# An attention walk over graph edges: double pairs instead of pairs, four of eight pairs kept in DRAM, and another order on TensorE

## The chip, the core and the metric

The kernel runs on one core of a Trainium2 chip. The metric is the time of one execution on the device in microseconds (us), lower is better.

## What is computed

The program is four stages on 6250 nodes with 256 features: graph attention (four heads) over 200,000 edges sorted by destination, a mixture-of-experts layer, a graph convolution of two layers with batch normalisation, and a second mixture of experts. The change touches the attention alone:

```python
feat = (h @ W).reshape(N, H, D)                      # N = 6250, H = 4, D = 64
el = jnp.einsum('nhd,hd->nh', feat, attn_l)
er = jnp.einsum('nhd,hd->nh', feat, attn_r)
e = jax.nn.leaky_relu(el[src] + er[dst], NEG_SLOPE)  # one score per edge and head
ex = jnp.exp(e - emax[dst])
denom = jax.ops.segment_sum(ex, dst, num_segments=N)
msg = feat[src] * (ex / denom[dst])[..., None]
rst = jax.ops.segment_sum(msg, dst, num_segments=N)
```

## The kernel before, in words

Edges are taken in blocks of 256, nodes in 49 tiles of 128. A *pair* is one block of edges together with one tile of destination nodes; there are 832 pairs, walked in `STEPS` = 104 steps of `UN` = 8. A table in DRAM (`table0`) holds one row of 264 floats for each source node: 256 features and 8 score terms.

**What one pair costs** (function and its engine, lines of the profile):
- `fetch` (GpSimd, L683): two indirect DMAs gather 2 x 128 rows of the table into `got`, one for each half of the block. 264 KB a pair.
- `make_onehot` (DVE, L743): the destination of each edge, compared with 0 to 127, gives a one-hot matrix, 128 x 256.
- `turn` (TensorE, L821): two bf16 matmuls transpose it into PSUM (`banks_t`, two banks in turn).
- `copy_onehot` (ScalarE, L722): brings the transposed one-hot into SBUF (`onehot_t`, four buffers).
- `spread` (TensorE, L832): six small matmuls, of 8 columns each, hand the destination's score term to every edge (`banks_e`). Their right side is addressed by the tile's number, by register arithmetic (FUSED_REGOPS).
- `score_sum`, `score_max`, `score_clamp` (DVE, L757, L761, L768): three small operations on the scores.
- `weights` (ScalarE, L726): the exponential.
- `messages` (DVE, L772): 512 features of each partition times the weights, into `msg`.
- `add_up` (TensorE, L843): two float32 matmuls with 261 columns sum the messages of each destination (`banks_a`); in the profile they are four passes.
- `collect` (DVE, L784): adds the result to the destination tile's accumulator in SBUF.

**The order** is written out by hand. Each engine runs its own loop over the steps (`steps`), with eight pairs written out in the body, and all meet by counting semaphores. In slot u of a step TensorE does add_up(u), turn(u+4), spread(u+3). DVE does score_sum(u+2), messages(u+1), score_max(u+2), collect(u), score_clamp(u+2), make_onehot of the next step. ScalarE does weights(u+1), copy_onehot(u+3). At the start of each step TensorE and DVE read the tile numbers of the step into registers (`tiles_of`, from `tpack3` and `tpack`).

**Kept pairs.** GpSimd doesn't gather all of a step's pairs during the walk. Of the eight, three (`KEPT` = 0, 3, 6; 312 in all) are gathered ahead, while the other engines still fill a table of counts for the later graph convolution (L589 to L651, "the fill"). They go from `got` to a DRAM buffer, `edge_rows`, by a store of SP (`keep_sp`, L705), and come back in the walk by one plain DMA of SP (`walk_sp`, L714). The other five (`LIVE`) are gathered by GpSimd in the walk, each as soon as messages of the same slot, one step before, have read the buffer. All stores of kept pairs have to land before GpSimd gathers the first live pair of a slot and before SP loads the first kept one. TensorE and DVE can start the walk once the fill is done.

Of the kernel before, what the change touches and what calls it, by code (L numbers as in the profile page):

```python
# [17 lines left out]
I32 = mybir.dt.int32  # L18
# [7 lines left out]
P = 128  # L26
D = 256
# [19 lines left out]
KEPT = (0, 3, 6)  # L47
LIVE = tuple(u for u in range(UN) if u not in KEPT)
NKEPT = len(KEPT) * STEPS
assert NKEPT % UN == 0  # L50
PCH = math.ceil(PAIRS / P)
# [76 lines left out]
def build(nc, x, src, dst, g0_w, g0_al, g0_ar, g0_bias, f0_gw, f0_gb, f0_w1, f0_b1, f0_w2, f0_b2,  # L128
# [17 lines left out]
    with ExitStack() as ctx:  # L146
# [110 lines left out]
        tpack3 = sb("tpack3", [1, PAIRS // 4], I32)  # L257
# [80 lines left out]
        def count_plan():  # L338
# [190 lines left out]
            def attend():  # L529
# [126 lines left out]
                s_g = [sem(f"{tag}_g{u}") for u in range(UN)]  # L656
                s_ld = [sem(f"{tag}_ld{u}") for u in range(UN)]
                s_st = [sem(f"{tag}_st{u}") for u in range(UN)]
                KROUNDS = NKEPT // UN
                zt = small[:, :].rearrange("p (u j h) -> p u j h", u=RB, j=2)  # L660
                banks_t = [psum[u % 2][:, 0:EB] for u in range(UN)]
                banks_e = [psum[2 + u % 2][:, 0:16].rearrange("p (j h) -> p j h", j=2) for u in range(UN)]
                banks_a = [psum[4 + u % RB] for u in range(UN)]

                def final(i):
                    return isinstance(i, int) and i == STEPS - 1

# [13 lines left out]
                def fetch(pool, u, pair):  # L681
                        for j in range(2):
                            pool.indirect_dma_start(out=got[:, u, j, :], out_offset=None, in_=table0,  # L683
                                                    in_offset=bass.IndirectOffsetOnAxis(
                                                        ap=src_sb[:, 2 * pair + j:2 * pair + j + 1], axis=0)
                                                    ).then_inc(s_g[u], 16)

                def fetch_edges(pool):
                        for n in range(NKEPT):
                            i, u = divmod(n, UN)  # L690
                            wait(pool, s_st[u], 16 * i)
                            fetch(pool, u, n)
                        for i in range(STEPS):
                            for u in LIVE:
                                if i:
                                    pool.wait_ge(s_m, UN * (i - 1) + u + 1)
                                else:
                                    pool.wait_ge(s_st[u], 16 * KROUNDS)
                                fetch(pool, u, pair_of(i, u))

                def keep_sp(sp):
                        for n in range(NKEPT):
                            i, u = divmod(n, UN)
                            sp.wait_ge(s_g[u], 32 * (i + 1))
                            sp.dma_start(edge_rows[n * EB:(n + 1) * EB, :].rearrange("(j p) d -> p j d", p=P),  # L705
                                         got[:, u, :, :]).then_inc(s_st[u], 16)
                        for u in range(UN):
                            sp.wait_ge(s_st[u], 16 * KROUNDS)

                def walk_sp(sp):  # L710
                        def load(i, u):

                            wait(sp, s_m, UN * (i - 1) + u + 1)
                            sp.dma_start(got[:, u, :, :], edge_rows[bass.ds(pair_of(i, u) * EB, EB), :].rearrange(  # L714
                                "(j p) d -> p j d", p=P)).then_inc(s_ld[u], 16)

                        rolled(sp, STEPS, lambda i: [load(i, u) for u in KEPT])

                def walk_act(act):
                        def copy_onehot(i, u):  # L720
                            act.wait_ge(s_t, UN * i + u + 1)
                            act.copy(onehot_t[:, u % RB, :, :].rearrange("p j n -> p (j n)"), banks_t[u]).then_inc(s_ht, 1)  # L722

                        def weights(i, u):
                            act.wait_ge(s_z, UN * i + u + 1)
                            act.activation(msg[:, u % RB, :, D:GW], zt[:, u % RB, :, 0:4], ACT.Exp).then_inc(s_w, 1)  # L726

                        for u in range(3):
                            copy_onehot(0, u)
                        weights(0, 0)  # L730

                        def body(i):
                            for u in range(UN):
                                if u + 1 < UN or not final(i):
                                    weights(i + (u + 1) // UN, (u + 1) % UN)
                                if u + 3 < UN or not final(i):
                                    copy_onehot(i + (u + 3) // UN, (u + 3) % UN)
                        steps(act, body)

                def walk_dve(dve):  # L740
                        def make_onehot(i, u):
                            c = 2 * pair_of(i, u)
                            dve.tensor_tensor(onehot[:, u, :, :], iota_n[:, :].unsqueeze(1).broadcast_to([P, 2, P]),  # L743
                                              dst_sb[:, bass.ds(c, 2)].unsqueeze(2).broadcast_to([P, 2, P]),
                                              ALU.is_equal).then_inc(s_oh, 1)

                        def score_sum(i, u):


                            dve.wait_ge(s_b, UN * i + u + 1)  # L750
                            if u in KEPT:
                                dve.wait_ge(s_ld[u], 16 * (i + 1))
                            else:
                                dve.wait_ge(s_g[u], 32 * (KROUNDS + i + 1))

                            wait(dve, s_w, UN * i + u - RB + 1)
                            dve.tensor_tensor(zt[:, u % RB, :, :], got[:, u, :, D:AW], banks_e[u], ALU.add).then_inc(s_c, 1)  # L757

                        def score_max(i, u):
                            dve.wait_ge(s_c, 2 * (UN * i + u) + 1)  # L760
                            dve.tensor_tensor(zt[:, u % RB, :, 0:4], zt[:, u % RB, :, 0:4], zt[:, u % RB, :, 4:8],  # L761
                                              ALU.max).then_inc(s_c, 1)

                        def score_clamp(i, u):

                            z = zt[:, u % RB, :, 0:4]
                            dve.wait_ge(s_c, 2 * (UN * i + u) + 2)
                            dve.tensor_scalar(z, z, 0.0, None, ALU.min).then_inc(s_z, 1)  # L768

                        def messages(i, u):  # L770
                            dve.wait_ge(s_w, UN * i + u + 1)
                            dve.tensor_tensor(  # L772
                                msg[:, u % RB, :, 0:D].rearrange("p j (h d) -> p j h d", h=HEADS),
                                got[:, u, :, 0:D].rearrange("p j (h d) -> p j h d", h=HEADS),
                                msg[:, u % RB, :, D:GW].unsqueeze(3).broadcast_to([P, 2, HEADS, HD]),
                                ALU.mult).then_inc(s_m, 1)

                        def collect(i, u, t):
                            n = UN * i + u
                            dve.wait_ge(s_a, n + 1)  # L780

                            wait(dve, s_acc, n)
                            cell = arena[:, bass.ds(t * AW, mw)]
                            dve.tensor_tensor(cell, cell, banks_a[u][:, 0:mw], ALU.add).then_inc(s_acc, 1)  # L784

                        dve.memset(msg[:, :, :, GW:AW], 1.0).then_inc(s_one, 1)
                        for u in range(UN):
                            make_onehot(0, u)
                        for u in range(2):
                            score_sum(0, u)  # L790
                            score_max(0, u)
                            score_clamp(0, u)
# [3 lines left out]
                        def body(i):  # L796
                            tile = tiles_of(dve, i, mybir.EngineType.DVE, tpack)
                            for u in range(UN):

                                two = (u + 2 < UN or not final(i)) and (i + (u + 2) // UN, (u + 2) % UN)  # L800
                                one = (u + 1 < UN or not final(i)) and (i + (u + 1) // UN, (u + 1) % UN)
# [12 lines left out]

                def walk_pe(pe):
                        def turn(i, u):
                            pe.wait_ge(s_oh, UN * i + u + 1)

                            wait(pe, s_ht, UN * i + u - 1)
                            for j in range(2):  # L820
                                last = pe.matmul(banks_t[u][:, j * P:(j + 1) * P], onehot16[:, u, j, :, 1], ident16[:, :],  # L821
# [1444 lines left out]
```

## Time and profile before

| | |
|---|---|
| time, median of 3 runs | 6419.37 us (6413.82 to 6493.2) |
| the profiled execution's own time | 6423.61 us |
| its span (first to last instruction) | 6421.9 us |
| mean granted clock of TensorE | 0.906 |
| TensorE busy, matmuls / weight loads | 81% / 66% of the span |
| DVE / ScalarE / GpSimd busy | 54% / 27% / 35% |

The profile is of one execution. Times in it count from the start of the span. PE is TensorE's matmuls and PEld its weight loads; POOL is GpSimd; ACT is ScalarE; SP issues DMAs. Engines with a q (PEldq) are their sequencers, which do register work. A timeline row is the start, the duration, engine, line and operation, how many of the same were merged into one row (x4), and in brackets the idle time of the engine before it and what ended it. Durations of instructions that follow each other overlap, so the price of one is better read from start to start. The end of a matmul is modelled. The gathers begin at about 258 us, the fill is done shortly before 1315 us, and the walk follows it until 2737 us.

### The profile page before, as it was taken

To read this page: it belongs to the slowest core of one execution; us is meant where nothing else is said; L and a number is where in the kernel's file an instruction comes from. 1 tells how busy PE (TensorE), PEld (TensorE's weight loads), DVE (VectorE), ACT (ScalarE), POOL (GpSimd) and SP (SyncE) were. 2 spreads that over 40 slices of the span, in tenths; PEclk is the share of its full clock that TensorE was granted. 3 is DMA by queue.
4 is the path that set the end of the run, shared out by engine and by line. 5 is a ranking of instruction groups with operands and counts; after the bars stand their busy time and mean duration, and the time that the engine had idled before them with its cause. 6 is when DMAs were issued, how large, how long until landed. Compare 5 with 4: busy or idle time off the path is not lost. (4 is left out here: it accounts for less than half of the span.)

```text
span 6421.9 us, 130539 instructions
## 1 busy us (share of the span) xinstructions
PE 5179.9 (81%) x37484; PEld 4265.7 (66%) x37485; DVE 3480.3 (54%) x10473; ACT 1724.0 (27%) x4193; POOL 2270.0 (35%) x2057
## 2 busy tenths in 40 slices
PE   2566655579999999937985999996999995399997
PEld 1443322257776776737974888885788884399997
DVE  6798766689999999974545111116111115422222
ACT  0335666632222222232324000002000001333332
POOL 1577777167777777712220000000000000622221
PEclk9898777789999999958998999997999997599998
DMA  4378888345555555534652444440222223466665
GB/s 127 119 224 269 281 280 293 143 143 158 158 159 158 158 158 159 155 117 152 181 155 75 156 150 156 163 156 2 101 92 97 93 96 103 157 182 182 180 180 166
DMA packets 448601, 1001.51 MB, mean 156 GB/s; under 512 B 56758, under 2 KB 314157, under 8 KB 428812
## 3 DMA queue, kind: packets, MB, share of 16 engines
q1 hardware_dynamic: 329116, 650.63, 31.3%
q0 software_dynamic: 112144, 268.88, 15.6%
q10 hardware_dynamic: 7200, 80.28, 3.2%
q8 instruction: 69, 1.13, 0.1%
q14 instruction: 72, 0.59, 0.0%
HBM read 713.64 MB, written 295.09 MB: 157 GB/s over the span
## 5 line engine op out<-in xcount | busy, mean ns | idle before, releaser
L683 POOL DMA_INDIRECT arena<-table,arena x1664 | 1803.0, 1084 | 678.2 <-issue 493.0
L1261 PE MATMUL banks<-arena 128*128 128x256 bf16 x14700 | 1626.3, 273 | 25.8 <-DMA arena<-counts 25.8
L1261 PEld LDWEIGHTS banks<-arena 128*128 128x128 f16 x14700 | 1440.9, 98 | 207.3 <-DMA arena<-counts 26.6
L843 PE MATMUL banks<-arena 128*128 128x261 f32 x3328 | 972.5, 416 | 109.5 <-DVE arena L784 105.3
L1880 POOL DMA_INDIRECT expert_in<-arena,slot x147 | 147.4, 1003 | 2285.2 <-DVEq L1821 2242.5
L617 PE MATMUL banks<-arena 128*128 128x392 bf16 x2368 | 608.2, 410 | 408.7 <-ACT banks L645 210.9
L617 PEld LDWEIGHTS banks<-arena 128*128 128x128 bf16 x2368 | 338.7, 149 | 677.6 <-issue 636.0
L1315 DVE TENSOR_TENSOR rings<-rings,banks 128x256 f32<-128x256 f32 x98 | 41.3, 421 | 1347.8 <-PE banks L1253 1347.8
L843 PEld LDWEIGHTS banks<-arena 128*128 128x128 f32 x3328 | 582.0, 195 | 178.3 <-DVE arena L784 113.3
L2096 PEld LDWEIGHTS banks<-yt_ring,arena 128*128 128x128 f32 x5184 | 607.8, 193 | 15.4 <-DVE yt_ring L1985 4.3
L2096 PE MATMUL banks<-yt_ring,arena 128*128 128x128 f32 x5184 | 609.1, 276 | 6.0 <-DVE yt_ring L1985 3.6
L1959 POOL DMA_INDIRECT x_kept<-rings,idx_ring x162 | 251.3, 1551 | 979.2 <-DMA x_kept<-rings,idx_ring 863.1
L2063 ACT ACTIVATE rings<-banks,b_sb 128x128 f32<-128x128 f32 x1296 | 370.4, 369 | 827.5 <-PE banks L2096 827.5
L592 DVE TENSOR_TENSOR arena<-rings,arena 128x784 bf16<-128x784 f16 x1184 | 589.9, 560 | 0.0
L2107 PE MATMUL banks<-arena,rings 128*128 x2592 | 585.9, 379 | 0.0
L772 DVE TENSOR_TENSOR arena<-arena 128x512 f32<-128x512 f32 x832 | 572.9, 689 | 5.2 <-ACT arena L726 2.2
L2107 PEld LDWEIGHTS banks<-arena,rings 128*128 128x128 f32 x2592 | 480.0, 190 | 58.6
L726 ACT ACTIVATE arena<-small 128x8 f32<-128x8 f32 x832 | 173.3, 208 | 1026.8 <-DVE small L768 976.1
L832 PE MATMUL banks<-arena,rings 128*128 x4992 | 395.8, 171 | 22.7 <-ACT rings L722 22.1
L640 ACT CAST arena<-banks 128x1568 f16<-128x1568 f32 x200 | 293.1, 1466 | 424.9 <-PE banks L617 423.8
L784 DVE TENSOR_TENSOR arena<-arena,banks 128x261 f32 x832 | 351.3, 422 | 35.5 <-PE banks L843 31.5
L832 PEld LDWEIGHTS banks<-arena,rings 128*128 128x128 bf16 x4992 | 286.4, 97 | 118.9 <-issue 40.1
(328 smaller groups left out, 4971.4 us busy)
## 6 DMA issues: line engine op xcount, KB each, us to landing
arena<-counts SPq DMA_DIRECT2D x100, 1568.0 KB, 6.6
arena<-in_L_ffn_W SPq DMA_DIRECT2D x114, 1024.0 KB, 5.1
edge_rows<-arena SPq DMA_DIRECT2D x312, 264.0 KB, 3.2
arena<-edge_rows SPq DMA_DIRECT2D x312, 264.0 KB
counts<-arena ACTq DMA_DIRECT2D x50, 1568.0 KB, 6.4
arena<-in_L_ffn_w SPq DMA_DIRECT2D x64, 1024.0 KB, 5.2
expert_in<-arena SPq DMA_DIRECT2D x25, 2028.0 KB
arena<-table,arena POOLq DMA_INDIRECT x1664, 3.9
```

Of the source, the lines that this page charges most:

```text
L592: last = dve.tensor_tensor(oh_k[:, p // KB % (OR // KB), :, :], keys16, kcols16[:, p:p + KB].unsqueeze(1).broadcast_to([P, KEYS, KB]), ALU ...
L617: last = pe.matmul(psum_all[:, bass.ds(bank, KEYS)], oh_b[:, p // LB % (OR // LB), :, p % LB], oh_k[:, p // KB % (OR // KB), :, p % KB], s ...
L640: act.copy(block16[:, t % 2, :, j * UW * WIN:(j + 1) * UW * WIN].rearrange("p a (b v) -> p b a v", b=UW), unit(u).rearrange("p b (a v) -> ...
L683: pool.indirect_dma_start(out=got[:, u, j, :], out_offset=None, in_=table0, in_offset=bass.IndirectOffsetOnAxis(ap=src_sb[:, 2 * pair + j: ...
L772: dve.tensor_tensor(msg[:, u % RB, :, 0:D].rearrange("p j (h d) -> p j h d", h=HEADS), got[:, u, :, 0:D].rearrange("p j (h d) -> p j h d", ...
L784: dve.tensor_tensor(cell, cell, banks_a[u][:, 0:mw], ALU.add).then_inc(s_acc, 1)
L832: last = pe.matmul(banks_e[u][:, j, :], onehot_t[:, u % RB, j, :], arena16[:, bass.ds(t * 24 + (parts_at + 8 * k), 8)], start=(k == 0), st ...
L843: last = pe.matmul(banks_a[u][:, 0:mw], onehot[:, u, j, :], msg[:, u % RB, j, 0:mw], start=(j == 0), stop=(j == 1))
L1261: last = pe.matmul(psum[u][:, 0:D], a_ring[:, u, a, :], parts[:, a, k, :], start=(a == 0 and k == 0), stop=(a == NT - 1 and k == 2))
L2063: last = act.activation(hmid[:, u, c, :], psum[2 * u + h][:, (c % 4) * P:(c % 4 + 1) * P], func, bias=b1_sb[:, :, :].rearrange("p e c -> p ...
L2096: last = pe.matmul(psum[2 * u + h][:, (f % 4) * P:(f % 4 + 1) * P], w1_ring[:, u, c, f * P:(f + 1) * P], cols(yt_ring[:, u, :], c), start= ...
L2107: last = pe.matmul(psum[6 + u][:, 0:D], hmid[:, u, f, :], arena[:, bass.ds(e * FC * D + f * D, D)], start=(f == 0), stop=(f == FC - 1))
```

## The change

- **Double pairs.** Two neighbouring pairs are worked as one, indexed q = 0 to 3 in a step (`UQ` = 4). make_onehot, the three score operations, messages, copy_onehot and weights each take both pairs in one instruction of twice the width; turn has four matmuls, spread twelve and add_up four. collect remains one for each pair, since each has its own tile. Semaphores count double pairs. The buffers of messages and of the transposed one-hot, four pairs deep, are now two double pairs deep.
- **Four kept.** `KEPT` = (0, 1, 4, 5): double pairs 0 and 2 of each step, 416 pairs in all, come from DRAM; double pairs 1 and 3 are gathered in the walk. A store or a load of kept rows moves a double pair.
- **TensorE's order** in slot q: spread(q+2), add_up(q), turn(q+3).
- **The others' order.** DVE: messages(q+1), score_sum(q+2), score_max(q+2), collect of the first pair of q, score_clamp(q+2), collect of the second, make_onehot of the next step. ScalarE: copy_onehot(q+3), weights(q+2).

The diff, cut to its core:

```diff
-KEPT = (0, 3, 6)
+KEPT = (0, 1, 4, 5)
 LIVE = tuple(u for u in range(UN) if u not in KEPT)
 NKEPT = len(KEPT) * STEPS
+UQ = UN // 2
...
+                def later_(i, q, k):
+
+                    if q + k >= UQ and final(i):
+                        return None
+                    return i + (q + k) // UQ, (q + k) % UQ
...
-                        for n in range(NKEPT):
-                            i, u = divmod(n, UN)
-                            wait(pool, s_st[u], 16 * i)
-                            fetch(pool, u, n)
+                        for n in range(NKEPT // 2):
+                            i, q = divmod(n, UQ)
+                            wait(pool, s_st[q], 16 * i)
+                            fetch(pool, q, 2 * n)
...
+                        def copy_onehot(i, q):
+                            act.wait_ge(s_t, UQ * i + q + 1)
+                            act.copy(turned[:, q % 2, :, :].rearrange("p j n -> p (j n)"), banks_t[q % 2]).then_inc(s_ht, 1)
...
                         def body(i):
-                            for u in range(UN):
-                                if u + 1 < UN or not final(i):
-                                    weights(i + (u + 1) // UN, (u + 1) % UN)
-                                if u + 3 < UN or not final(i):
-                                    copy_onehot(i + (u + 3) // UN, (u + 3) % UN)
+                            for q in range(UQ):
+                                three, two = later_(i, q, 3), later_(i, q, 2)
+                                if three:
+                                    copy_onehot(*three)
+                                if two:
+                                    weights(*two)
...
-                                if two:
-                                    score_sum(*two)
                                 if one:
                                     messages(*one)
                                 if two:
+                                    score_sum(*two)
                                     score_max(*two)
-                                collect(i, u, tile(u))
+                                collect(i, q, 0, tile(2 * q))
                                 if two:
                                     score_clamp(*two)
+                                collect(i, q, 1, tile(2 * q + 1))
                                 if not final(i):
-                                    make_onehot(i + 1, u)
+                                    make_onehot(i + 1, q)
...
+                        def spread(i, q, tile):
+
+                            pe.wait_ge(s_ht, UQ * i + q + 1)
+
+                            wait(pe, s_z, UQ * i + q - 1)
+                            for v in range(2):
+                                t = tile(v)
...
-                            for u in range(UN):
-
-                                add_up(i, u)
-                                if u + 4 < UN or not final(i):
-                                    turn(i + (u + 4) // UN, (u + 4) % UN)
-                                if u + 3 < UN or not final(i):
-                                    spread(i + (u + 3) // UN, (u + 3) % UN, tile(u))
+                            for q in range(UQ):
+                                three, two = later_(i, q, 3), later_(i, q, 2)
+                                if two:
+                                    spread(*two, lambda v: tile(2 * q + v))
+                                add_up(i, q)
+                                if three:
+                                    turn(*three)
```

## Rows read from the trace of the kernel before

**Rows 1.** Stretches: us; busy PE, PEld, DVE, ACT, POOL; clock, DMA share, GB/s
```profile
250.00:1150.00 900.00, 531.90 (x2124) 303.74 (x2125) 702.43 (x1369) 483.61 (x331) 702.22 (x624) 0.82 0.80 259
1325.00:2735.00 1410.00, 1283.25 (x9917) 988.49 (x9916) 1288.84 (x4958) 387.87 (x1653) 1086.10 (x1026) 0.97 0.56 158
```

**Rows 2.** Groups by line, walk: count | busy us, mean ns | idle before
```profile
L772 DVE TENSOR_TENSOR arena<-arena 128x512 f32<-128x512 f32 x822 | 566.0, 689 | 3.0
```

**Rows 3.** Timeline of the steady walk: start us, us, engine, line, operation
```profile
1858.53 0.16 DVE L757 TENSOR_TENSOR small<-arena,banks 128x16 f32<-128x16 f32 x1
...
1858.61 0.68 DVE L772 TENSOR_TENSOR arena<-arena 128x512 f32<-128x512 f32 x1
...
1859.21 0.16 DVE L761 TENSOR_TENSOR small<-small 128x8 f32<-128x8 f32 x1
...
1859.37 1.12 PE L843 MATMUL banks<-arena 128*128 128x261 f32 x4
...
1859.69 0.42 DVE L743 TENSOR_TENSOR arena<-iota_n,arena 128x256 f32<-128x256 f32 x1
...
1860.03 0.16 DVE L757 TENSOR_TENSOR small<-arena,banks 128x16 f32<-128x16 f32 x1
...
1860.33 0.28 PE L821 MATMUL banks<-ident,arena 128*128 128x128 bf16 x2
```

**Rows 4.** Timeline at the end of one turn of the walk's loop
```profile
1865.06 0.74 PEld L843 LDWEIGHTS banks<-arena 128*128 128x128 f32 x4 [1.12 <-DVE arena L784]
...
1866.05 0.28 PE L821 MATMUL banks<-ident,arena 128*128 128x128 bf16 x2
...
1867.43 0.28 PE L821 MATMUL banks<-ident,arena 128*128 128x128 bf16 x2
```

**Rows 5.** Timeline of TensorE alone: half of an adding up
```profile
1860.93 0.68 PE L843 MATMUL banks<-arena 128*128 128x261 f32 x2
```

**Rows 6.** Timeline of the walk's start
```profile
1315.34 0.37 PE L821 MATMUL banks<-ident,arena 128*128 128x128 bf16 x2
1315.52 0.17 DVE L757 TENSOR_TENSOR small<-arena,banks 128x16 f32<-128x16 f32 x1 [3.09 <-PE banks L832]
...
1315.75 0.37 ACT L722 CAST rings<-banks 128x256 bf16<-128x256 f32 x1 [0.75 <-PE banks L821]
...
1320.64 0.94 POOL L683 DMA_INDIRECT arena<-table,arena  x1 [0.30 <-issue]
```

**Rows 7.** Timeline where TensorE's spread waits for ScalarE's copy
```profile
1323.26 0.35 ACT L722 CAST rings<-banks 128x256 bf16<-128x256 f32 x1
...
1323.85 0.50 PE L832 MATMUL banks<-arena,rings 128*128 x6 [0.18 <-ACT rings L722]
...
1324.21 1.13 PE L843 MATMUL banks<-arena 128*128 128x261 f32 x4
```

**Rows 8.** One line each: duration ns min/median/max, first and last start us, form
```profile
L784 DVE TENSOR_TENSOR arena<-arena,banks x832: 410/422/430, 1320.8 to 2736.1; 128x261 f32 x167
L640 ACT CAST arena<-banks x200: 1457/1466/1471, 321.7 to 1301.1; 128x1568 f16<-128x1568 f32 x100
L832 PEldq FUSED_REGOPS  x2496: 46/46/178, 1314.8 to 2731.6; - x192
```

**Rows 9.** Stretches, line L683 (gathers) alone: us; busy POOL, clock, DMA share
```profile
257.00:1164.00 907.00, 712.89 (x634) 0.82 0.81 262
1100.00:1150.00 50.00, 39.03 (x37) 0.74 0.89 295
```

**Rows 10.** The page's DMA issues: KB each, median us to landing
```profile
edge_rows<-arena SPq DMA_DIRECT2D x312, 264.0 KB, 3.2
arena<-table,arena POOLq DMA_INDIRECT x1664, 3.9
```

**Rows 11.** Timeline of TensorE alone at the low clock
```profile
1850.51 1.90 PE L843 MATMUL banks<-arena 128*128 128x261 f32 x4 [1.04 <-DVE arena L784]
1852.20 0.42 PE L821 MATMUL banks<-ident,arena 128*128 128x128 bf16 x2
```

More of the change, by code:

```diff
@@ L46 @@
 STEPS = PAIRS // UN
-KEPT = (0, 3, 6)
+KEPT = (0, 1, 4, 5)
 LIVE = tuple(u for u in range(UN) if u not in KEPT)
 NKEPT = len(KEPT) * STEPS
+UQ = UN // 2
+KEPT_Q = tuple(u // 2 for u in KEPT[::2])
+LIVE_Q = tuple(u // 2 for u in LIVE[::2])
 assert NKEPT % UN == 0
+assert all(a % 2 == 0 and b == a + 1 for k in (KEPT, LIVE) for a, b in zip(k[::2], k[1::2]))
 PCH = math.ceil(PAIRS / P)
@@ L786, in walk_dve @@
                         dve.memset(msg[:, :, :, GW:AW], 1.0).then_inc(s_one, 1)
[L787 to L792, printed above, removed]
+                        for q in range(UQ):
+                            make_onehot(0, q)
+                        for q in range(2):
+                            score_sum(0, q)
+                            score_max(0, q)
+                            score_clamp(0, q)
@@ L797, in body @@
                             tile = tiles_of(dve, i, mybir.EngineType.DVE, tpack)
-                            for u in range(UN):
-                                two = (u + 2 < UN or not final(i)) and (i + (u + 2) // UN, (u + 2) % UN)
-                                one = (u + 1 < UN or not final(i)) and (i + (u + 1) // UN, (u + 1) % UN)
-                                if two:
-                                    score_sum(*two)
+                            for q in range(UQ):
+                                two, one = later_(i, q, 2), later_(i, q, 1)
                                 if one:
@@ L813, in walk_dve, with turn @@
                         steps(dve, body)
                 def walk_pe(pe):
[L816 to L821, printed above, removed]
+                        def turn(i, q):
+                            pe.wait_ge(s_oh, UQ * i + q + 1)
+                            wait(pe, s_ht, UQ * i + q - 1)
+                            for j in range(4):
+                                last = pe.matmul(banks_t[q % 2][:, j * P:(j + 1) * P], hot2_16[:, q, j, :, 1], ident16[:, :],
@@ L835, in spread, with add_up @@
                             last.then_inc(s_b, 1)
-                        def add_up(i, u):
-                            n = UN * i + u
+                        def add_up(i, q):
+                            n = UQ * i + q
                             pe.wait_ge(s_m, n + 1)
-                            wait(pe, s_acc, n - RB + 1)
-                            for j in range(2):
-                                last = pe.matmul(banks_a[u][:, 0:mw], onehot[:, u, j, :], msg[:, u % RB, j, 0:mw],
-                                                 start=(j == 0), stop=(j == 1))
+                            wait(pe, s_acc, 2 * (n - 1))
+                            for v in range(2):
+                                for j in range(2):
+                                    last = pe.matmul(banks_a[q % 2][v][:, 0:mw], hot2[:, q, 2 * v + j, :],
+                                                     weight[:, q % 2, 2 * v + j, 0:mw], start=(j == 0), stop=(j == 1))
```

159 lines of the change are left out of this document (80 added, 79 removed).

## The prediction

> **What bounds the kernel now.** I read the stretches first, to find where the walk lies and who is busy in it; then the groups of its lines, for idle time; then the timeline, pair by pair, because busy time doesn't say what one pair costs when instructions overlap.
>
> The walk's first score sum starts at 1315.5 us [rows 6] and its last collect ends at 2736.5 [rows 8]: 1421 us for 832 pairs, 13.67 us for each of 104 steps of eight. In it DVE is busy 91%, TensorE 91%, GpSimd 77%, and the granted clock is 0.97 [rows 1]. DVE has no idle time before its largest instruction, 3.0 us in 822 [rows 2]. In the steady part a pair takes 1.50 us from score sum to score sum (1858.53 to 1860.03), with DVE's six instructions one behind the other: DVE sets the pace [rows 3]. TensorE is close behind: just after a stall it does a pair in 1.38 us (1866.05 to 1867.43) [rows 4]. Eight pairs make 12.0; the other 1.6 us of a step is the turn of the loop, where the tile numbers are read, with one gap of 1.12 us on TensorE [rows 4].
>
> What TensorE does in a pair: adding up from 1859.37 to the next transposition at 1860.33, 0.96 us for four passes [rows 3]; transposition 0.28 [rows 3]; spread 0.36 (1323.85 to 1324.21) [rows 7]. Today the spread taken is that of a pair transposed before the last adding up, so ScalarE's copy between the two lies under about 1 us of matmuls. Keep that in mind.
>
> Before the walk GpSimd gathers 312 kept pairs and the 10 gathers of the first live pairs: 634 gathers by 1164 [rows 9]. It then waits some 155 us for the walk, so today this stage costs nothing.
>
> **The change, part by part.**
>
> *Larger DVE instructions.* 256 more elements cost 0.27 us (0.42 at 256 elements, 0.68 at 512) [rows 3]. Start to start, messages take 0.60 (1858.61 to 1859.21), and the one-hot with 256 elements 0.34 (1859.69 to 1860.03) [rows 3]. Doubled: 0.60 + 2 x 0.27 = 1.14 and 0.34 + 0.27 = 0.61. Two collects at 0.34 (taken as the one-hot's price, which has nearly its size), the second waiting some 0.04 for the first: 0.72. Score sum about 0.10, and now score max stands right behind it, so its wait for the sum's 0.16 us [rows 3] is no longer covered: 0.22 for both, where 0.16 was. Max and clamp 0.15. Together 2.84 us for a double pair, against 3.00. By DVE alone this gives 0.16 x 4 = 0.6 us a step back.
>
> *TensorE's order.* It is now spread(q+2), adding up(q), transposition(q+3); and the next round begins with spread(q+3). So the double pair just transposed is the one to be spread next, with nothing between. Its one-hot must go through ScalarE first: transposition(q+3), copy(q+3), spread(q+3) is a chain, adding up(q+1) is queued behind the waiting spread on TensorE's in-order queue, and transposition(q+4) behind that. All of this repeats every double pair. Its length at full clock:
> - spread: 2 x 0.36 = 0.72, and the second tile's address arithmetic now falls in the middle (three of 0.046, at most 0.178 [rows 8]): 0.90 taken, 0.72 the lower bound;
> - adding up: 0.96 for four passes, and each further pass 0.22 (four passes last 1.12, two 0.68) [rows 3, 5]: 0.96 + 0.88 = 1.84;
> - transposition: 0.28 for two, 0.06 for each more: 0.40 to the end of the last;
> - to ScalarE: 0.04 (end 1315.71, start 1315.75) [rows 6];
> - the copy of 512 elements: 256 take 0.354 and 1568 take 1.466 [rows 7, 8], so 0.85 ns an element: 0.57;
> - back to TensorE: 0.24 (copy ends 1323.61, spread starts 1323.85) [rows 7].
>
> The sum is 3.99 us for a double pair, 2.0 a pair against 1.50. DVE's 2.84 and TensorE's own 2.76 (2 x 1.38) are both covered by it. So is most of the loop's turn: the 1.12 us gap of weight loads [rows 4] now lies over the wait for the copy, which is 0.85 from matmul to matmul. I cost it at nothing (were it bare: 104 x 1.1 = 115 us). The messages have about 3 us of slack, and the copy has no other ScalarE work in front of it: weights(q+1) was released by the adding up before.
>
> For the copy, the rows give 0.354 us at 256 elements. The Trainium skill, "ScalarE: Activation LUTs", section "Rules for kernel authors", budgets about 0.3 us an instruction and 0.83 ns an element. By that the copy would be an estimated 0.72 us, the period 4.15 and the walk about 64 us longer than by mine; the slope agrees with the rows, the fixed part is above them.
>
> *The clock.* A wait of 0.85 us in each double pair makes TensorE less dense. At the low clock (half) an adding up of one pair takes 1.69 (1850.51 to 1852.20) instead of 0.96 [rows 3, 11], 1.5 more for two; the transposition gains about 0.24: period 5.73. The granted clock was 0.97 in the walk with TensorE busy 91%, and 0.82 in the fill with it busy 59% [rows 1]; the new walk has it busy about 3.1 of 4 us. I take 0.94, nearer the walk's row: 12% of the time at the low level, so 1/(0.88/3.99 + 0.12/5.73) = 4.14 us. Bounds: 3.99 at clock 1.00, 4.48 at 0.82. Over 416 double pairs: 1722 us (1660 to 1864). Against 1421: +301 (+239 to +443); with the short spread and full clock 3.81, +164.
>
> *Four of eight kept.* 104 pairs more are gathered, stored and loaded. GpSimd needs 840 gathers where 634 were done by 1164 [rows 9]. The other 206 run at 1.35 us (50 us / 37 [rows 9]) beside the fill and at 1.24 (0.94 + 0.30 [rows 6]) once it is over; half and half, 1.30: 268 us, to 1432, the last kept one ending 10 us before, at 1422. Then its landing 3.9, the store 3.2 and the first load about the same with issue 0.37 each [rows 10]: the walk starts at about 1434 instead of 1315.5, **+118**. Bounds: all at 1.24, +105; all at 1.43 (907/634), +145. This is no longer covered, since the walk waits for it: 155 us of idle GpSimd are gone and 118 more are needed. In the walk GpSimd has 8 gathers a step instead of 10, at most 12 of 16 us: covered. The loads are two of 528 KB a step, asked for a step ahead: covered. The later stages are untouched.
>
> **Sum.** The profiled execution's span 6421.9 + 118 + 301 = 6841. Its own time was 6423.6, 4 above the median of the runs, so the forecast is 6838.
>
> **Rivals.**
> 1. *The copy is hidden after all; not slower.* If TensorE let the ready adding up pass the waiting spread, the chain falls away, and DVE's 2.84 and the loop's 1.1 decide: 12.46 a step, 1296 us, -125 + 118: 6415. For it: TensorE is then free 30% of its time. Against: where the spread waited for the copy, it stood idle until 1323.85 and the adding up came after [rows 7], though there the messages were hardly earlier. It decides from a period of 3.13 us on ((1421 - 118)/416); up to 3.44 it stays within 2%. The Trainium skill, "TensorE: Matmul & The Clock Gate", section "Architectural detail: the array is 16x 32x32, not 1x 128x128", calls the queue a partial reorder window that can pull weight loads ahead of matmuls in flight; the trace shows such loads, but no matmul that passes another.
> 2. *The late start is hidden*: the kept gathers end with the fill, and the rest as forecast: 6838 - 118 = 6720. It needs 1.26 us a gather (1045/832) from the first to the last; the rows say 1.35 to 1.43 beside the fill [rows 9].
> 3. *The clock sags as in the fill or further*: 0.82 gives 6980; at 0.70 (60% of the time low) the period is 4.88 and the time 7147. For it: the wait comes in every double pair. Against: with a gap of 1.1 us at every turn of the loop [rows 4] the walk's clock still came to 0.97 [rows 1].
>
> **How the numbers follow.** Chances: forecast with its own bounds (3.81 to 4.48 us a double pair) 83%, the first rival 6%, the second 3%, the third beyond 6980 7%, faster by over 2% 1% (it needs 2.83 us, DVE's floor, and no turn of the loop). Range 6700 to 6980: from +164 and +118 with full clock (6701) to the clock of the fill (6980). 2% of 6419 is 128 us, about what a measurement can tell from no change: faster 0.02, same 0.06, slower 0.92.
>
> **What would show it.** In the walk, TensorE idle about 0.8 us before L832's successor, released by the copy, 416 times; DVE's collect waiting for TensorE about 1 us each; collects of one double pair 4.1 us from those of the last; transposition's end to the copy's start 0.04 and the copy 0.57. Granted clock 0.92 to 0.96. GpSimd's gathers without a pause until about 1432, and the first score sum near 1434. I am wrong if the collects come every 2.8 to 3.1 us (the chain isn't there), if the copy takes far more or less than 0.57, or if the walk starts near 1315.

## The result, and the profile after

| | before | changed |
|---|---|---|
| median | 6416.46 us (6412.08 to 6493.2, 10 runs) | 6775.41 us (6771.31 to 6779.22, 10 runs) |
| ratio | | 1.0546, 95% interval 1.0518 to 1.0574 |
| span of the profiled execution | 6421.9 us | 6773.7 us |
| first score sum / end of the last collect | 1315.5 / 2736.5 us | 1437.3 / 3093.5 us |
| the walk | 1421 us, 1.71 a pair | 1656 us, 3.98 a double pair |
| after the walk | 3685 us | 3680 us |

The ratio is that of the means, into which the one run of 6493.2 us enters (the other nine lie from 6412 to 6426); the medians give 1.056. The change costs 352 us of the span: the walk starts 122 us later and takes 235 us more; the rest gains 5. The page's busy line and granted clock:

```profile
PE 5184.4 (77%) x37484; PEld 4276.0 (63%) x37485; DVE 3418.2 (50%) x8393; ACT 1652.4 (24%) x3361; POOL 2340.3 (35%) x2057
...
PEclk8898777679999999996799899999899998589999
```

TensorE has as many instructions and as much busy time as before; the time that came on top is idle. The stretches (same columns as [rows 1]):

```profile
250.00:1150.00 900.00, 538.32 (x2111) 304.48 (x2112) 698.50 (x1359) 479.17 (x327) 702.53 (x621) 0.80 0.78 257
...
1315.00:1430.00 115.00, 3.14 (x36) 2.50 (x36) 8.07 (x6) 8.26 (x5) 87.19 (x92) 0.51 0.75 231
...
1500.00:2700.00 1200.00, 936.19 (x7239) 728.10 (x7239) 896.31 (x2110) 231.65 (x602) 693.95 (x603) 1.00 0.46 136
```

The fill's row is nearly that of before. From 1315 to 1430 us hardly any engine but GpSimd works (87 us of 115; DVE and ScalarE 8 each). In the walk TensorE is busy 78%, DVE 75% (91% each before [rows 1]), and the clock is 1.00 throughout, not 0.97. Who waits in the walk, 1500 to 3000 us (waited for: us in total, times, longest):

```profile
ACT rings L737 <- PE banks L838: 1201.5, 376, 3.3
...
PE banks L851 <- ACT rings L737: 330.4, 377, 0.9
DVE arena L802 <- PE banks L863: 275.1, 376, 0.8
```

377 times in 1500 us, once in 3.98 us, TensorE's spread waits for ScalarE's copy, 0.88 us each. DVE, without idle time before its messages in [rows 2], now waits for TensorE at each first collect. The timeline of one double pair, to set beside [rows 3] and [rows 7]:

```profile
1902.11 0.99 PE L851 MATMUL banks<-arena,rings 128*128 x12 [0.93 <-ACT rings L737]
...
1903.00 2.02 PE L863 MATMUL banks<-arena 128*128 128x261 f32 x8
1903.17 1.23 DVE L790 TENSOR_TENSOR arena<-arena 128x1024 f32<-128x1024 f32 x1 [0.21 <-issue]
...
1904.86 0.39 PE L838 MATMUL banks<-ident,arena 128*128 128x128 bf16 x4
...
1905.28 0.59 ACT L737 CAST rings<-banks 128x512 bf16<-128x512 f32 x1 [3.29 <-PE banks L838]
...
1906.12 0.97 PE L851 MATMUL banks<-arena,rings 128*128 x12 [0.88 <-ACT rings L737]
...
1906.96 2.02 PE L863 MATMUL banks<-arena 128*128 128x261 f32 x8
```

The chain can be read off: spread at 1902.11, adding up 0.89 later, transposition at 1904.86, its end at 1905.25, the copy from 1905.28 to 1905.87, the next spread at 1906.12, before which TensorE stood idle for 0.88 us. The adding up behind that spread, at 1906.96, was ready long before: its messages were written by 1904.40 (1903.17 + 1.23). The walk's start, to set beside [rows 6]:

```profile
1431.47 0.95 POOL L698 DMA_INDIRECT arena<-table,arena  x1 [0.30 <-issue]
...
1433.05 0.94 POOL L698 DMA_INDIRECT arena<-table,arena  x1 [0.63 <-DMA edge_rows<-arena]
...
1437.27 0.19 DVE L774 TENSOR_TENSOR small<-arena,banks 128x32 f32<-128x32 f32 x1 [113.83 <-DMA arena<-edge_rows]
```

GpSimd gathers without a pause until 1432 us and waits for a store of kept rows before its last four; DVE waits 113.83 us for the first load.

### The profile page after: what moved, and what is told of

The parts are those of the page before. It is cut to its first block and busy times, and to the rows that moved or that the text cites. A ratio compares the mean times of both kernels' runs of the same rounds, so it can differ in the third digit from the quotient of the medians.

```text
span 6773.7 us, 122590 instructions
## 1 busy us (share of the span) xinstructions
PE 5184.4 (77%) x37484; PEld 4276.0 (63%) x37485; DVE 3418.2 (50%) x8393; ACT 1652.4 (24%) x3361; POOL 2340.3 (35%) x2057
## 5 line engine op out<-in xcount | busy, mean ns | idle before, releaser
L698 POOL DMA_INDIRECT arena<-table,arena x1664 | 1873.2, 1126 | 961.5 <-DVE arena L790 497.7
L863 PE MATMUL banks<-arena 128*128 128x261 f32 x3328 | 842.3, 396 | 1.2 <-DVE arena L790 1.2
L851 PE MATMUL banks<-arena,rings 128*128 x4992 | 411.7, 172 | 475.2 <-ACT rings L737 365.3
L851 PEld LDWEIGHTS banks<-arena,rings 128*128 128x128 bf16 x4992 | 297.0, 96 | 623.7 <-issue 545.2
L863 PEld LDWEIGHTS banks<-arena 128*128 128x128 f32 x3328 | 599.1, 190 | 77.1 <-DVE arena L790 1.7
L2128 PE MATMUL banks<-arena,rings 128*128 x2592 | 585.9, 379 | 0.0
L737 ACT CAST rings<-banks 128x512 bf16<-128x512 f32 x416 | 243.4, 585 | 1322.6 <-PE banks L838 1322.6
L802 DVE TENSOR_TENSOR arena<-arena,banks 128x261 f32 x832 | 356.5, 428 | 386.1 <-PE banks L863 306.7
L790 DVE TENSOR_TENSOR arena<-arena 128x1024 f32<-128x1024 f32 x416 | 508.8, 1223 | 21.3 <-issue 21.3
```

Source lines behind the costliest of these rows:

```text
L698: pool.indirect_dma_start(out=got2[:, q, j, :], out_offset=None, in_=table0, in_offset=bass.IndirectOffsetOnAxis(ap=src_sb[:, 2 * pair + j ...
L790: dve.tensor_tensor(weight[:, q % 2, :, 0:D].rearrange("p j (h d) -> p j h d", h=HEADS), got2[:, q, :, 0:D].rearrange("p j (h d) -> p j h ...
L802: dve.tensor_tensor(cell, cell, banks_a[q % 2][v][:, 0:mw], ALU.add).then_inc(s_acc, 1)
L851: last = pe.matmul(banks_e[q % 2][:, 2 * v + j, :], turned[:, q % 2, 2 * v + j, :], arena16[:, bass.ds(t * 24 + (parts_at + 8 * k), 8)], s ...
L863: last = pe.matmul(banks_a[q % 2][v][:, 0:mw], hot2[:, q, 2 * v + j, :], weight[:, q % 2, 2 * v + j, 0:mw], start=(j == 0), stop=(j == 1))
L2128: last = pe.matmul(psum[6 + u][:, 0:D], hmid[:, u, f, :], arena[:, bass.ds(e * FC * D + f * D, D)], start=(f == 0), stop=(f == FC - 1))
```

## The experiments

Each is one edit of the changed kernel, where nothing else is said. The kernel before ran beside them at 6418 to 6419 us, to which the ratios are.

### Adding up between transposition and spread

```diff
+                                add_up(i, q)
                                 if two:
                                     spread(*two, lambda v: tile(2 * q + v))
-                                add_up(i, q)
                                 if three:
                                     turn(*three)
```

> The changed kernel with one edit: in each slot TensorE does add_up(q), spread(q+2), turn(q+3), so that adding up lies between the transposition of a double pair and its spread. Theory (the chain transposition, ScalarE's copy, spread sets the period of 3.97 us): the copy lies under an adding up of 1.86 us, TensorE's wait of 0.9 us before the spread goes from the middle slots, and the period falls to 2.9 to 3.1 us, DVE's or TensorE's own length, with part of the loop's turn on top; the walk takes 1270 to 1340 us instead of 1656, the whole 6390 to 6480. Rival, DVE's new order and its two-deep buffers set the period: it stays at 3.9 to 4.0 and the whole at about 6770. In both the walk starts at about 1437 us.

Measured: 6528.49 us, ratio 1.0171 (1.0154 to 1.0188), 247 us less than the changed kernel; the walk 1435 to 2843, so 1408 us, with a period of 3.30 us in the middle of a step and 3.38 on average. The spread no longer waits for ScalarE. With everything else of the change in place, the order on TensorE thus costs 247 us. But the time expected was 6390 to 6480: DVE, which now sets the period, is slower than worked out. Its timeline:

```profile
1902.82 1.22 DVE L790 TENSOR_TENSOR arena<-arena 128x1024 f32<-128x1024 f32 x1
...
1903.96 0.18 DVE L774 TENSOR_TENSOR small<-arena,banks 128x32 f32<-128x32 f32 x1
...
1904.17 0.17 DVE L779 TENSOR_TENSOR small<-small 128x16 f32<-128x16 f32 x1
...
1904.18 2.02 PE L863 MATMUL banks<-arena 128*128 128x261 f32 x8 [0.73 <-DVE arena L790]
...
1904.50 0.43 DVE L802 TENSOR_TENSOR arena<-arena,banks 128x261 f32 x1 [0.15 <-issue]
1904.84 0.17 DVE L786 TENSOR_SCALAR small<-small 128x16 f32<-128x16 f32 x1
...
1905.14 0.43 DVE L802 TENSOR_TENSOR arena<-arena,banks 128x261 f32 x1
...
1905.49 0.68 DVE L760 TENSOR_TENSOR arena<-iota_n,arena 128x512 f32<-128x512 f32 x1
...
1906.04 0.45 PE L851 MATMUL banks<-arena,rings 128*128 x12
1906.09 1.22 DVE L790 TENSOR_TENSOR arena<-arena 128x1024 f32<-128x1024 f32 x1
...
1906.34 0.38 PE L838 MATMUL banks<-ident,arena 128*128 128x128 bf16 x4
```

From score max to the first collect 0.33 us pass, where 0.08 were forecast, and from clamp to the second collect 0.30, where 0.12 were.

The move does a second thing. The spread's twelve matmuls now take 0.30 us (1906.04 to 1906.34), where they took 0.84 to 0.89. What fills the difference in the trace is the address arithmetic of TensorE's sequencer (PEldq FUSED_REGOPS, L851, six of 0.046 us or more for each spread). In the changed kernel it starts only when the wait for the copy is over, from 0.2 us before the spread's first matmul to 0.7 after it, between the weight loads. With adding up first it runs under adding up (1904.31 to 1905.21 in this double pair). So about 0.55 us of the chain's spread, and part of its way back from ScalarE, go with arithmetic and not with matmuls.

### DVE's order, with and without the chain

To the edit above, a second one in DVE's slot:

```diff
                                 if one:
                                     messages(*one)
                                 if two:
                                     score_sum(*two)
-                                    score_max(*two)
                                 collect(i, q, 0, tile(2 * q))
                                 if two:
-                                    score_clamp(*two)
-                                collect(i, q, 1, tile(2 * q + 1))
+                                    score_max(*two)
                                 if not final(i):
                                     make_onehot(i + 1, q)
+                                if two:
+                                    score_clamp(*two)
+                                collect(i, q, 1, tile(2 * q + 1))
```

> TensorE's slot add_up(q), spread(q+2), turn(q+3), as in the run with adding up first (period 3.30 us, 6528), and DVE's slot as messages(q+1), score_sum(q+2), first collect, score_max(q+2), make_onehot, score_clamp(q+2), second collect, so that no instruction that waits for the one ahead of it follows it directly. Theory: with the chain gone DVE sets the period, and 0.4 to 0.5 us of its 3.30 are waits between neighbours that also delay the collects' address arithmetic: period 2.75 to 2.95, walk 1190 to 1280 us, the whole 6310 to 6400, faster than the kernel before. Rival, the weights, now released later, or the one-hot come late to TensorE: 3.2 or more, 6500.

Measured: 6364.26 us, ratio **0.9916 (0.9902 to 0.9929)**, faster than the kernel before by 0.8%; the walk 1437 to 2682 us, 1245. DVE's timeline:

```profile
1900.24 1.22 DVE L790 TENSOR_TENSOR arena<-arena 128x1024 f32<-128x1024 f32 x1
...
1901.38 0.18 DVE L774 TENSOR_TENSOR small<-arena,banks 128x32 f32<-128x32 f32 x1
1901.48 0.42 DVE L802 TENSOR_TENSOR arena<-arena,banks 128x261 f32 x1
...
1901.82 0.17 DVE L779 TENSOR_TENSOR small<-small 128x16 f32<-128x16 f32 x1
...
1901.90 0.68 DVE L760 TENSOR_TENSOR arena<-iota_n,arena 128x512 f32<-128x512 f32 x1
...
1902.50 0.17 DVE L786 TENSOR_SCALAR small<-small 128x16 f32<-128x16 f32 x1
1902.58 0.42 DVE L802 TENSOR_TENSOR arena<-arena,banks 128x261 f32 x1
...
1902.96 1.28 DVE L790 TENSOR_TENSOR arena<-arena 128x1024 f32<-128x1024 f32 x1
```

Two instructions that depend on each other now have another between them. Each starts 0.08 to 0.10 us after a small one ahead of it, or 0.34 to 0.38 after a collect: 2.72 us from messages to messages (1900.24 to 1902.96), 2.99 on average with the loop's turn. With DVE's order as the only difference, a double pair takes 0.4 us less on average (3.38 before) and 0.55 less in the middle of a step (3.27 before). The profile names the part that the forecast left out: each collect has register arithmetic on DVE's sequencer before it, 116 to 194 ns, median 150 (L802). In the changed order it begins only once the wait ahead of it, for the neighbour's result, is over; with adding up first it runs from 1904.28 to 1904.46, behind score max's start at 1904.17, and the collect starts at 1904.50; with the spacing it runs from 1902.10 to 1902.29, under the one-hot. That fits the 0.25 us (0.33 instead of 0.08), but no run takes the arithmetic away and leaves the wait.

With TensorE left as in the changed kernel, and DVE's order alone spaced apart (score_sum, messages, score_max, first collect, score_clamp, make_onehot, second collect):

> The changed kernel with TensorE's order as it is and only DVE's slot changed: score_sum(q+2), messages(q+1), score_max(q+2), first collect, score_clamp(q+2), make_onehot, second collect. Theory: DVE needs 3.27 us of a period of 3.97 that TensorE's chain sets, so making DVE shorter by 0.4 us moves nothing: 6755 to 6795. Rival, DVE's adjacent waits are part of the path: 0.1 to 0.4 us of each double pair come back, 6600 to 6730.

Measured: 6774.34 us, ratio 1.0553 (1.0537 to 1.0569): 1 us from the changed kernel. Waits, 1500 to 3000 us:

```profile
PE banks L852 <- ACT rings L737: 330.1, 377, 0.9
DVE small L774 <- PE banks L852: 215.5, 376, 0.7
DVE arena L802 <- PE banks L864: 195.8, 359, 0.6
```

TensorE's wait is what it was (330 us), and what DVE saved it waits, now at two places. A shorter engine that isn't the bound gives nothing.

### The copy, made shorter and longer

```diff
-                            act.copy(turned[:, q % 2, :, :].rearrange("p j n -> p (j n)"), banks_t[q % 2]).then_inc(s_ht, 1)
+                            for v in range(2):
+                                act.copy(turned[:, q % 2, 2 * v:2 * v + 2, :].rearrange("p j n -> p (j n)"),
+                                         banks_t[q % 2][:, v * EB:(v + 1) * EB]).then_inc(s_ht, 1)
...
                             for v in range(2):
+                                pe.wait_ge(s_ht, 2 * (UQ * i + q) + v + 1)
                                 t = tile(v)
```

> The changed kernel in its own orders, but ScalarE copies the transposed one-hot in two halves of 256 elements (two instructions, each with its own signal), and the spread of the first tile waits for the first half alone. Theory: the copy's first half, 0.354 us instead of 0.585, is what stands in the chain, the second lies under the spread of the first tile: period 3.97 - 0.23 = 3.74, the whole 96 us less, 6670 to 6700, though ScalarE does one instruction more. Rival, the copy isn't in the path: 6775 or, by the extra instruction, a little more.

Measured: 6715.14 us, ratio 1.0465 (1.0449 to 1.0481): 60 us less, though ScalarE does more. The mechanism holds, the size was 96. The timeline tells why:

```profile
1905.32 0.65 ACT L738 CAST rings<-banks 128x256 bf16<-128x256 f32 x2 [3.02 <-PE banks L840]
...
1905.90 1.10 PE L852 MATMUL banks<-arena,rings 128*128 x12 [0.62 <-ACT rings L738]
...
1906.87 1.36 PE L864 MATMUL banks<-arena 128*128 128x261 f32 x5
```

The spread starts 0.58 us after the copies begin, where it was 0.84; but it takes 0.97 (1905.90 to 1906.87) and not 0.84 to 0.89. It isn't the second half that it waits for, since that was copied by 1905.97. The added wait makes the second tile's address arithmetic start late (at 1906.29 in the trace, for 0.16 us), and the weight loads stand idle for 0.17. 0.26 saved and 0.1 given back come to about the 0.14 us by which the period shrank (3.98 to 3.84 on average), times 416.

The other way, the same copy a second time over the first, with a wait between:

```diff
+                            act.copy(turned[:, q % 2, :, :].rearrange("p j n -> p (j n)"), banks_t[q % 2]).then_inc(s_dup, 1)
+                            act.wait_ge(s_dup, UQ * i + q + 1)
                             act.copy(turned[:, q % 2, :, :].rearrange("p j n -> p (j n)"), banks_t[q % 2]).then_inc(s_ht, 1)
```

> The changed kernel, but ScalarE makes each copy of the transposed one-hot twice, the second over the first and after a wait for it, and signals TensorE after the second. Theory: the copy is in the chain, so each of 416 double pairs becomes longer by a copy and its wait, 0.58 to 0.65 us: 7015 to 7045. Rival, something other than the copy sets the period (DVE's sequence, GpSimd's gathers): ScalarE is busy 25% and has room for it, so nothing changes, 6775.

Measured: 7669.49 us, ratio 1.1948 (1.189 to 1.2005), some 640 us beyond the forecast's middle. The wait and a stretch of the walk (columns of [rows 1]):

```profile
PE banks L854 <- ACT rings L740: 366.0, 245, 1.5
```
```profile
1500.00:2000.00 500.00, 372.98 (x2037) 274.30 (x2036) 255.20 (x593) 109.42 (x255) 165.63 (x168) 0.69 0.33 92
```

TensorE waits 1.49 us each time (366.0/245) instead of 0.88: 0.61 more, as the theory has it, and over 416 double pairs 254 us. The rest goes with the clock, 0.69 here and 0.61 in the next 500 us, where it had been 1.00: from 1500 to 2600 us an adding up takes 3.16 us on average, where it took 1.86. The double pair came to 6.1 us, 2.1 more for a wait that is 0.6 longer.

### Transposition ahead of adding up

```diff
                                 if two:
                                     spread(*two, lambda v: tile(2 * q + v))
-                                add_up(i, q)
                                 if three:
                                     turn(*three)
+                                add_up(i, q)
```

> The changed kernel with TensorE's slot as spread(q+2), turn(q+3), add_up(q): the spread stays where the change put it, the transposition moves ahead of adding up, whose 1.86 us then cover ScalarE's copy. Theory (the chain was the bound, and with the chain gone DVE's own sequence is: 3.27 us from messages to messages where adding up came first): period 3.2 to 3.3 us, the walk 1380 to 1410 us, the whole 6490 to 6530, as with adding up first. Rival, the order add_up, spread, turn was held up by TensorE's scores coming late: then this order, which has them early, is faster than 6490. If the chain is not the cause: 6770.

Measured: 7354.39 us, ratio 1.1458 (1.1439 to 1.1477). Neither theory had this. A wait and a stretch:

```profile
PE banks L838 <- DVE arena L760: 501.5, 277, 1.9
```
```profile
1500.00:2000.00 500.00, 331.79 (x2232) 258.55 (x2231) 276.32 (x651) 74.55 (x186) 185.82 (x186) 0.72 0.36 101
```

The wait for the copy is gone, and a worse one stands in its place: the transposition waits for DVE's one-hot, 1.81 us each time (501.5/277). The one-hot buffer is one step deep: one-hots are made four double pairs ahead and transposed three ahead, so in every slot turn(q+3) needs what DVE makes at the end of slot q-1, behind both collects, and those wait for add_up(q-1). Ahead of add_up(q), the transposition holds it up: adding up, collects, one-hot, transposition, adding up is a chain. The clock is 0.72.

With DVE's spaced order on top (score_sum, messages, score_max, first collect, score_clamp, make_onehot, second collect), the one-hot comes a collect earlier:

> TensorE as in the run before it (spread, turn, add_up), and DVE's slot as score_sum(q+2), messages(q+1), score_max(q+2), first collect, score_clamp(q+2), make_onehot, second collect: each instruction that waits for the one ahead of it gets another between. Theory: the adjacent dependent pairs (score sum and max, first and second collect) hold DVE's sequencer too, so the address arithmetic of the collects is no longer hidden, which is why DVE needs 3.27 us and not the 2.84 forecast; spaced apart they give 0.4 to 0.5 us of each double pair back: period 2.75 to 2.9, the walk 1230 to 1310, the whole 6350 to 6430. Rival, the wider instructions themselves cost more than worked out, or GpSimd's gathers slow DVE: the period stays at 3.2 to 3.3 and the whole at 6490 to 6530.

Measured: 6655.66 us, ratio 1.0369 (1.0352 to 1.0387), the clock 1.00, the period 3.70 on average:

```profile
1904.11 1.98 PE L864 MATMUL banks<-arena 128*128 128x261 f32 x8
...
1906.30 0.43 DVE L802 TENSOR_TENSOR arena<-arena,banks 128x261 f32 x1 [0.83 <-PE banks L864]
...
1906.72 0.68 DVE L760 TENSOR_TENSOR arena<-iota_n,arena 128x512 f32<-128x512 f32 x1
...
1907.46 0.40 PE L839 MATMUL banks<-ident,arena 128*128 128x128 bf16 x4 [1.09 <-DVE arena L760]
...
1907.70 1.98 PE L864 MATMUL banks<-arena 128*128 128x261 f32 x8
```

The same chain, at full clock: adding up at 1904.11, the first collect 2.19 later, the one-hot from 1906.72 to 1907.40, transposition, the next adding up at 1907.70: 3.59 us. So the changed kernel's place for the transposition, behind adding up, is right; its place for the spread isn't.

### The order alone, in the kernel before

Single pairs, three of eight kept, TensorE's slot spread(u+3), add_up(u), turn(u+4), and ScalarE's copy_onehot(u+3) ahead of weights(u+1).

> The kernel before, single pairs and three of eight kept, with the changed kernel's order alone: TensorE does spread(u+3), add_up(u), turn(u+4), so that each pair is transposed, copied and spread with nothing between, and ScalarE does copy_onehot(u+3) ahead of weights(u+1). Theory: the chain is spread 0.36, adding up 0.96, transposition 0.28, 0.04, copy 0.35, 0.25 or 0.30: 2.25 us a pair instead of 1.50; the loop's turn is covered. 832 x 2.25 = 1872 us of walk against 1421, the whole 6840 to 6890. Rival, the order is harmless and the double width or the two-deep buffers did it: 6420.

Measured: 7958.08 us, ratio 1.2397 (1.2372 to 1.2422). A stretch of the walk and its timeline:

```profile
1500.00:2000.00 500.00, 377.63 (x1684) 252.37 (x1681) 226.42 (x845) 81.84 (x282) 169.37 (x176) 0.50 0.28 76
```

```profile
1900.35 2.08 PE L843 MATMUL banks<-arena 128*128 128x261 f32 x4
...
1902.64 0.43 DVE L784 TENSOR_TENSOR arena<-arena,banks 128x261 f32 x1 [1.89 <-PE banks L843]
...
1902.98 0.17 DVE L768 TENSOR_SCALAR small<-small 128x8 f32<-128x8 f32 x1
...
1903.46 0.52 PE L832 MATMUL banks<-arena,rings 128*128 x6 [0.82 <-DVE small L768]
...
1903.84 1.65 PE L843 MATMUL banks<-arena 128*128 128x261 f32 x3
```

The clock is 0.50 throughout, the period 3.6 us a pair. The chain in it isn't the one meant: the spread waits 0.82 us for score_clamp, not for the copy. Three ahead, with two score banks, spread(u+3) needs clamp(u+1), which stands behind collect(u-1). The run shows that this order is ruinous without the double width as well; it doesn't price the copy's chain.

### The late start

Two of eight kept, `KEPT = (0, 1)`:

> The changed kernel with two of eight pairs kept instead of four, KEPT = (0, 1): 208 pairs gathered before the walk, three double pairs of each four gathered in it. Theory of the start: the gathers before the walk end under the fill (about 840 us), so the first score sum is back at about 1315 us instead of 1437; the walk's period is the chain's 3.97 us unless GpSimd's 12 gathers of 1.25 to 1.45 us a step (15.0 to 17.4 us against the chain's 15.9) set it: 1656 to 1800 us for the walk, the whole 6650 to 6800. If the late start had another cause than the kept gathers, it would stay at 1437.

Measured: 6642.65 us, ratio 1.0349 (1.0328 to 1.037). The first score sum, on DVE's timeline:

```profile
1294.39 0.19 DVE L774 TENSOR_TENSOR small<-arena,banks 128x32 f32<-128x32 f32 x1 [2.91 <-PE banks L851]
```

The walk starts at 1294 us and takes 1662, with GpSimd's 12 gathers a step just inside the chain's period. So the kept gathers are the cause of the late start.

The kernel before, with four of eight kept, `KEPT = (0, 2, 4, 6)`, and nothing else:

> The kernel before, single pairs and its own orders, with only KEPT = (0, 2, 4, 6) changed: four of eight kept. Theory: the price of the four kept is the late start and nothing else: first score sum at about 1435 us instead of 1315, the walk as before 1421 us or a little less (DVE sets it, GpSimd's gathers weren't short), the whole 6530 to 6545. Rival: GpSimd's gathers limited the walk before, then the walk gets shorter by up to 1.2 us a step and the late start is given back: 6410 to 6450.

Measured: 6520.89 us, ratio 1.0159 (1.0139 to 1.0179), 101.5 us over the kernel before. The same place:

```profile
1435.15 0.17 DVE L757 TENSOR_TENSOR small<-arena,banks 128x16 f32<-128x16 f32 x1 [126.20 <-DMA arena<-edge_rows]
```

The start is 120 us late; the walk takes 1406 us (1435.2 to 2841.5) where it took 1421, so 15 us are given back. GpSimd has one pair less to gather in each step; whether that or the new places of the kept pairs gives them back wasn't tried.

## Why the prediction was right, and where it wasn't

- **The chain** (3.99 us a double pair at full clock) was right, and with it the direction. Measured (forecast): spread 0.84 to 0.89 (0.90), adding up 1.86 (1.84), transposition 0.39 (0.40), to ScalarE 0.04 (0.04), copy 0.59 (0.57), back 0.25 to 0.30 (0.24); together 3.98. Adding up put between ends it, the shorter and the longer copy move it, DVE's order doesn't. Shown.
- **The copy by the row, not by the page.** The Trainium skill, "ScalarE: Activation LUTs", section "Rules for kernel authors", budgets about 0.3 us an instruction and 0.83 ns an element, by which the copy would be an estimated 0.72 us; it took 0.585. Line and slope from this kernel's rows were nearer.
- **The loop's turn at nothing** held: from spread to spread the four slots of a step take 3.9 to 4.0 us each at the median, so none of them carries the 1.1 us gap of before.
- **The late start**: +122 (forecast +118), by the gathers' rate: 836 of the 840 by 1432 us, where all were forecast, so the last kept one ended 5 us later than the 1422 forecast. Two and four kept pairs show the cause.
- **The clock** is the term of the sum that was mis-sized, and with the wrong sign. 0.94 was taken, +62 us of the +301; the granted clock was 1.00, better than before's 0.97, so the term is 0, and this is nearly all of the 63 us between 6838 and 6775. A mean clock between two rows with other patterns of work was no ground for it. It wasn't a safe miss either: the third rival had the right mechanism, and with waits of 1.5 to 1.8 us instead of 0.9 (the copy made twice, the transposition ahead of adding up) it came true.
- **DVE's own length** (2.84 us) was mis-sized in the part on DVE: 3.30 when it sets the period. It lay under the chain, so the sum didn't feel it, but the first rival's 6415 did: with the chain away the time was 6528, not 6415 (which is a span; by the forecast's own last step the time would be 6412). Spaced apart, the sequence takes 2.72.
- **The first rival**, that TensorE would take a ready adding up ahead of the waiting spread, is out: each of 377 spreads in 1500 us waited and adding up came after it. The Trainium skill, "TensorE: Matmul & The Clock Gate", section "Architectural detail: the array is 16x 32x32, not 1x 128x128", names weight loads as what the reorder window pulls ahead; the trace agrees in that no matmul passes another here.

## What to carry to other kernels

Before counting instructions, follow each result through every engine and back, and see what each engine does between the two ends: a round trip with nothing between is the period, however short the engines' own lists are. When an order is changed, check for each moved step what its buffer's depth makes it wait for, and whether its address arithmetic still lies under other work; the fix for one chain made a worse one here until adding up, and not the transposition, was put between. Space dependent neighbours on one engine by an instruction that doesn't depend on them, and count work moved ahead of a stage as free only up to the idle time that the stage leaves.

## What the runs showed of the hardware

- **The clock of TensorE falls off steeply with the pattern of its waits.** Granted clock in the walk: 1.00 with a wait of 0.9 us in every 3.98; 1.00 with 1.2 in every 3.7; 0.97 before, with one gap of 1.1 in every 13.7; 0.72 with 1.8 in every 5.4; 0.57 to 0.69 with 1.5 in every 6.1; 0.50 with single pairs and 0.9 in every 3.6. The length of the wait alone doesn't order them: 0.9 us stands beside 1.00 and beside 0.50. The periods are themselves longer where the clock is low, and what in the pattern decides was not settled.
- **Address arithmetic behind a wait is bare time.** Twelve small matmuls with addresses computed in registers took 0.84 to 0.89 us behind a wait, and 0.30 where the arithmetic ran under an adding up.
- **Waits between neighbours on DVE** cost 0.25 us ahead of an instruction with register-computed addresses, against 0.12 for the wait alone (score sum to score max, 0.21 start to start in place of 0.09).
- **Gathers beside the fill may slow it, which isn't shown**: the fill's last matmul ended at 1280 us with 208 pairs kept (one profile), at 1301 and 1302 with 312, and at 1298 to 1318 with 416 (nine profiles). The last two overlap, and the cause wasn't tried.
